# Degree one-hots in 16-bit with columns innermost, and z_out rows by one-hot products

## The chip, the cores and the metric

The kernel runs on one core of one Trainium2 chip. The metric is device time in microseconds of one execution. Its engines are TensorE (PE, with PEld for its weight loads), VectorE (DVE), ScalarE (ACT), GpSimd (POOL) and SyncE (SP); DMA transfers are issued from SP, ACT and POOL.

## What is computed

A two-layer graph network over 6250 nodes with 256 features and 200,000 edges. The part that matters here is the first layer's graph step:

```python
in_deg = jnp.minimum(segment_sum(ones, dst, num_segments=6250), 511)
out_deg = jnp.minimum(segment_sum(ones, src, num_segments=6250), 511)
edge_proj = edge_attr @ W_sum + b_sum
sum3d = segment_sum(edge_proj, src, num_segments=6250)
cent_term, vor_term = sigmoid(...), sigmoid(...)
return x + z_in[in_deg] + z_out[out_deg] + cent_term + vor_term + sum3d
```

Beside it stands an attention ("mix") over the same nodes. A feed-forward, a second graph step that gathers by edge, a second mix and a mixture of experts follow; the change does not touch them.

## The kernel before, in words

The nodes are 50 tiles (NT) of 125 rows (P); R holds their features. The edges lie on 128 partitions in 1563 columns.

**Ranking (to about 499 us).** DVE works out where each edge's attribute row goes when edges are sorted by source. As soon as the first columns are ranked, POOL begins the scatter: one indirect DMA a column (L734) writes 128 rows of 129 numbers (the attributes and the source's number) into one of three arrays in HBM. Columns 0 to 1099 go to rows_by_src_a, to 1449 to rows_by_src_b, the rest to rows_by_src_c. The attributes come through a ring of three slots of 11 columns, loaded by SP; POOL casts the keys of 11 columns into each slot (L722). POOL runs the whole scatter in program order, beside all that follows.

**Degree counts (499 to 1158 us).** A node's number is split into a high digit (42 values) and a low digit (150 values). For 12 columns at a time, 131 groups for the sources and 131 for the targets, DVE compares the low digits with 0 to 149 (L760) and the high digits with 0 to 41 (L763) and writes both one-hots as bf16 into one of three slots of `hots`. The table `numbers` that both are compared with is fp32 in PSUM. PE then makes four products a group (L1129), three columns each, whose sum counts degrees; the low one-hots are the moving operand, 450 numbers that lie one behind the other.

**Front chain (1158 to 1639 us).** The counts go through HBM to come back by tile; then follow layer statistics, the terms, attention, and the mix that is added to R, the last by DVE alone.

**z_in (1639 to 1757 us).** For each tile PE spreads the degrees over 128 partitions (L1224), DVE makes a one-hot of 4 x 125 columns (L975), PE multiplies it with the table z_in in four pieces (L1235; an fp32 matmul is two records), and DVE adds the result to R (L968).

**Windows of a and b (1771 to 2236 us).** DVE clears the sum `acc`. ACT then loads windows of 768 sorted rows; for each DVE makes a one-hot of the keys (L1006), PE multiplies (L1246), and DVE adds the product to its block of `acc` (L999). There are 234 windows of a and 108 of b. ACT does not load a window before the scatter is far enough: before windows 0, 9, 18, ... of a it waits for ring parts 106, 107, 108, ... (part n ends with column 11 (n + 1)), and before those of b for all columns of a and b. The section ends with a barrier of all engines, so it also waits for the last scattered column.

**Windows of c and z_out (2236 to 2339 us).** 88 windows of 384 rows (L1329, L1370, L1315). Beside them POOL gathers z_out rows by the out-degree, one indirect DMA a tile (L1299), and DVE adds them to R (L1321), one every second window from the tenth and the rest at the end. Then the summed attributes are projected and added.

Of the kernel before, what the change touches and what calls it, by code (L numbers as in the profile page):

```python
# [23 lines left out]
P = 125  # L24
# [81 lines left out]
def program(nc, a, out):  # L106
# [265 lines left out]
    win1_base = sbuf(s12, "win1_base", [128, NW1])  # L372
    z_idx = sbuf(s12, "z_idx", [128, NT], I32)
    src_f, dst_f = XT[:, 0 * EC:1 * EC], XT[:, 1 * EC:2 * EC]
# [14 lines left out]
    with ExitStack() as ctx:  # L389
# [36 lines left out]
        def _(sp):  # L426
# [20 lines left out]
            sp.wait_ge(x_in, 32)  # L447
            sp.wait_ge(pads_set, 8)

        @block.gpsimd  # L450
        def _(pool):
# [13 lines left out]
            pool.memset(ones[:], 1.0).then_inc(iotas, 1)  # L465
            pool.memset(z_idx[:], 0).then_inc(pads_set, 1)

# [78 lines left out]
    with s01, ExitStack() as ctx:  # L546
# [9 lines left out]
        ZC = MAX_DEGREE // 128  # L556
        z_table = w_qkv[:, 0:ZC * D]
        deg_row = sbuf(ctx, "deg_row", [NT, P])
        lane_i, lane, z_base = sbuf(ctx, "lane_i", [128, 1], I32), sbuf(ctx, "lane", [128, 1]), sbuf(ctx, "z_base", [128, ZC])
# [6 lines left out]
        digits = ((sbuf(ctx, "src_high", [Q, EC], BF16), sbuf(ctx, "src_low", [Q, EC], BF16)), (dst_digits[:, 0:EC], dst_digits[:, EC:2 * EC]))  # L566
        hots = sbuf(ctx, "hots", [Q, SLOTS * STEP], BF16)
        xn = hots[0:P, 0:4 * D].bitcast(F32)
        cv = hots[0:P, 4 * D:12 * D].bitcast(F32)
# [30 lines left out]
        pctx = psum(ctx, "pctx", 1)  # L600
        numbers = pctx[:, 0, 0:LOW]
        zeros = ptr[:].rearrange("p b c -> p (b c)")
# [5 lines left out]
        weights_in, mix_w_in, v_ones = sem("weights_in"), sem("mix_w_in"), sem("v_ones")  # L608
        lanes, z_in, deg_spread, z_hot_ready, z_ready, z_added = (sem(s) for s in ("lanes", "z_in", "deg_spread", "z_hot_ready", "z_ready", "z_in_added"))

        def z_hot(t):
# [131 lines left out]
        def _(dve):  # L743
# [100 lines left out]
            for which, deg in ((0, deg_out), (1, deg_in)):  # L844
                ch.step(dve.tensor_copy(deg[:], ptr[0:P, which, 0:NT]))
            ch.step(dve.tensor_scalar(z_idx[0:P, :], deg_out[:], float(MAX_DEGREE - 1), None, ALU.min))
            by_target = by_tile[:, ABREAST * P:2 * ABREAST * P]
            ch.step(dve.tensor_tensor(deg_row[:], by_target[:, 0:P], by_target[:, P:2 * P], ALU.add))
            ch.step(dve.tensor_tensor(deg_row[:], deg_row[:], by_target[:, 2 * P:3 * P], ALU.add))
            ch.step(dve.tensor_scalar(deg_row[:], deg_row[:], float(MAX_DEGREE - 1), None, ALU.min))  # L850
            dve.wait_ge(lanes, 1)
# [113 lines left out]
            def add_z(t):  # L965

                dve.wait_ge(z_ready, t + 1)
                dve.tensor_tensor(Rt(t), Rt(t), pqkv[0:P, t % 4, 0:D], ALU.add).then_inc(z_added, 1)  # L968
# [11 lines left out]
            add_z(NT - 1)  # L980
            falls = dve.value_load(unsorted[0:1, 0:1], min_val=0, max_val=E)
# [34 lines left out]
        def _(act):  # L1016
# [105 lines left out]
        def _(pe):  # L1122
            def count(which):
                for t, (c, width) in enumerate(GROUPS):
                    n = t + which * len(GROUPS)
                    o = n % SLOTS * STEP
                    pe.wait_ge(onehot_ready, n + 1)
                    for j in range(0, width, ABREAST):
                        mm = pe.matmul(pqkv[0:ABREAST * HI, which, 0:ABREAST * LOW], hots[:, o + LO + j * HI:o + LO + (j + ABREAST) * HI],  # L1129
                                       hots[:, o + j * LOW:o + (j + ABREAST) * LOW], start=(c + j == 0), stop=True, skip_group_check=True)  # L1130
                    mm.then_inc(counted_to, 1)
# [88 lines left out]
            def spread_degrees(t):  # L1220

                if t >= 2:
                    pe.wait_ge(z_hot_ready, t - 1)
                pe.matmul(ptr[:, t % 2, 0:P], ident[0:NT, t:t + 1].to_broadcast([NT, 128]), deg_row[:], start=True, stop=True).then_inc(deg_spread, 1)  # L1224

            pe.wait_ge(z_in, 16)
            pe.wait_ge(o_read, NT)
            spread_degrees(0)
            spread_degrees(1)
            for t in range(NT):  # L1230
                pe.wait_ge(z_hot_ready, t + 1)
                if t >= 4:
                    pe.wait_ge(z_added, t - 3)
                for c in range(ZC):
                    mm = pe.matmul(pqkv[0:P, t % 4, 0:D], z_hot(t)[:, c * P:(c + 1) * P], z_table[:, c * D:(c + 1) * D], start=(c == 0), stop=(c == ZC - 1))  # L1235
                mm.then_inc(z_ready, 1)
                if t + 2 < NT:
                    spread_degrees(t + 2)
            pe.wait_ge(z_added, NT)

# [19 lines left out]
    with s12, ExitStack() as ctx:  # L1260
# [4 lines left out]
        w_sum = sbuf(ctx, "w_sum", [128, D])  # L1265
        ZU, Z_FROM = 12, 10
        z_rows = sbuf(ctx, "z_rows", [128, ZU * D])
# [3 lines left out]
        z_rows_in = [sem(f"z_rows_in{u}") for u in range(ZU)]  # L1271
        z_added = sem("z_added")
        wsum_in, hot_ready, win_summed, acc_done, y_ready, y_added = (
# [18 lines left out]

        @block.gpsimd
        def _(pool):
            def gather_z(t):
                if t >= ZU:
                    pool.wait_ge(z_added, t - ZU + 1)
                u = t % ZU
                pool.indirect_dma_start(z_rows[:, u * D:(u + 1) * D], None, a["L0_gnn_z_out"],  # L1299
                                        bass.IndirectOffsetOnAxis(ap=z_idx[:, t:t + 1].bitcast(U32), axis=0)).then_inc(z_rows_in[u], 16)  # L1300

            for t in range(NT):
                gather_z(t)

        @block.vector
        def _(dve):
# [9 lines left out]

            def add_z_out(t):

                u = t % ZU
# [3 lines left out]
            blocks, turns = [], 0  # L1323
            for g in range(NWC + 2):
# [12 lines left out]
                if g >= Z_FROM and (g - Z_FROM) % 2 == 0 and turns < NT:  # L1337
                    add_z_out(turns)
                    turns += 1
            for t in range(turns, NT):  # L1340
                add_z_out(t)

            dve.wait_ge(z_added, NT)

# [1388 lines left out]
```

## Time and profile before

| | us |
|---|---|
| median of 3 runs (5555.29 to 5561.64) | 5555.67 |
| the profiled execution | 5546.67 |
| its span | 5544.9 |
| DVE / PE / POOL busy | 3509.0 / 3886.7 / 3440.2 |

One execution was recorded by the hardware's profiler. A row of a view by stretch gives the busy time of each engine in it, in us, with the number of instructions in brackets, then the granted share of TensorE's clock, the mean busy share of the 16 DMA engines and what they moved. A row of a timeline gives the start, the duration, the engine, the line, the operation and what it writes and reads; an instruction's start may lie before the end of the one ahead of it on the same engine, since they are pipelined, so a rate is read from start to start. An instruction that lies across a cut is counted on both sides.

### The profile page before, as it was taken

Reading aid. Unit: us, or ns where it says so; the run is one execution under the profiler, and the core shown is the slowest. Engines: PE = TensorE matmul, PEld = TensorE weight load, DVE = VectorE, ACT = ScalarE, POOL = GpSimd, SP = SyncE. Lnnn points to the kernel's source line nnn. Section 1 sums busy time; section 2 is a strip of 40 time slices with the busy share of each in tenths; the row PEclk is TensorE's granted clock in tenths of the full one; section 3 lists DMA queues with packets and bytes.
Section 4 is the critical chain, followed back from the end, with each engine's and each line's share of the span. In section 5 each row is a group of like instructions: output and inputs, shape, how many; then the busy total and the mean of one; then the engine's idle time right before and its main releaser. Section 6 shows DMA issues by size and latency. Waiting matters only on the chain. (4 is left out here: it accounts for less than half of the span.)

```text
span 5544.9 us, 60193 instructions
## 1 busy us (share of the span) xinstructions
PE 3886.7 (70%) x16766; PEld 2845.0 (51%) x16766; DVE 3509.0 (63%) x6937; ACT 807.5 (15%) x1994; POOL 3440.2 (62%) x3634
## 2 busy tenths in 40 slices
PE   0003666648948999789977777777667767667995
PEld 0001222214647999668854444444444444456884
DVE  8998999985475888862446656665344344374114
ACT  8600000033310000032220000000000000041331
POOL 2777777777787666301147777777777777502552
PEclk9999999999979999999988877778888787768997
DMA  5333333333335999610043333334333333222225
GB/s 133 104 102 98 104 104 104 104 100 103 104 90 171 375 377 372 197 20 1 4 119 104 105 103 104 104 104 106 105 106 106 106 105 105 77 75 73 73 72 176
DMA packets 580264, 665.25 MB, mean 120 GB/s; under 512 B 197588, under 2 KB 442644, under 8 KB 579694
## 3 DMA queue, kind: packets, MB, share of 16 engines
q0 software_dynamic: 138240, 344.36, 20.8%
q1 hardware_dynamic: 290984, 172.04, 11.4%
q10 hardware_dynamic: 150726, 145.11, 7.9%
q8 instruction: 143, 2.34, 0.2%
q14 instruction: 171, 1.40, 0.1%
HBM read 521.17 MB, written 140.06 MB: 119 GB/s over the span
## 5 line engine op out<-in xcount | busy, mean ns | idle before, releaser
L1864 POOL DMA_INDIRECT rows<-projected_rows,pw_in x1564 | 1497.8, 958 | 550.3 <-issue 474.1
L2121 PE MATMUL pg<-rows,hot 128*125 x3328 | 1133.0, 480 | 551.8 <-SPq L1848 467.9
L734 POOL DMA_INDIRECT rows_by_src_a<-ring,pos_src x1100 | 1078.7, 981 | 319.8 <-issue 304.9
L2121 PEld LDWEIGHTS pg<-rows,hot 128*125 128x125 f32 x3328 | 713.7, 231 | 952.8 <-issue 851.9
L1876 DVE TENSOR_TENSOR agg<-agg,pg 125x256 f32 x832 | 348.9, 419 | 859.9 <-PE pg L2121 857.3
L1129 PE MATMUL pqkv<-hots 128*126 128x450 bf16 x1042 | 458.4, 595 | 213.3 <-DVE hots L763 213.3
L1246 PE MATMUL pqkv<-hots,XT 128*128 128x125 f32 x4104 | 462.4, 276 | 16.6 <-DVE hots L1006 16.5
L1246 PEld LDWEIGHTS pqkv<-hots,XT 128*128 128x128 f32 x4104 | 461.0, 192 | 18.2 <-issue 15.7
L1950 DVE SCALAR_TENSOR_TENSOR hot<-pw_in,m_block_first,g_numbers 128x250 f32<-128x250 f32 x832 | 392.3, 472 | 98.8 <-issue 46.4
L1129 PEld LDWEIGHTS pqkv<-hots 128*126 128x126 bf16 x1042 | 194.0, 217 | 478.2 <-DVE hots L763 402.5
L734 POOL DMA_INDIRECT rows_by_src_b<-ring,pos_src x350 | 372.8, 1065 | 101.7 <-issue 96.9
L1006 DVE SCALAR_TENSOR_TENSOR hots<-XT,win_base,iota_f 128x750 f32<-128x750 f32 x342 | 340.6, 996 | 27.5 <-DMA XT<-rows_by_src_a 21.6
L760 DVE TENSOR_TENSOR hots<-pctx,src_low 128x1800 bf16<-128x1800 f32 x131 | 262.3, 2002 | 0.0
L760 DVE TENSOR_TENSOR hots<-pctx,XT 128x1800 bf16<-128x1800 f32 x131 | 262.2, 2001 | 0.0
L272 PE MATMUL pqkv<-d_cnt,lower 128*128 128x50 f32 x4 | 1.3, 435 | 361.7 <-DVEq L237 361.7
L2591 DVE TENSOR_TENSOR XT<-e_py,e_b 128x256 f32<-128x256 f32 x112 | 47.5, 424 | 326.5 <-PE e_py L2657 326.5
L2560 POOL DMA_INDIRECT moe_results<-XT,e_row_to x112 | 120.2, 1073 | 159.7 <-DVE XT L2591 155.9
L2646 PE MATMUL e_ph<-XT 128*128 128x256 f32 x896 | 204.2, 381 | 2.4 <-ACT XT L2607 1.2
L2657 PE MATMUL e_py<-e_w,XT 128*128 x896 | 202.5, 379 | 0.0
L1509 POOL TENSOR_SCALAR agg<-agg,deg 125x256 f32<-125x256 f32 x50 | 46.1, 925 | 245.7 <-PE f_py L1717 245.6
L2552 POOL DMA_INDIRECT XT<-moe_rows,e_row_from x112 | 108.4, 968 | 137.4 <-SPq L2524 103.6
L272 PEld LDWEIGHTS pqkv<-d_cnt,lower 128*128 128x128 f32 x4 | 1.0, 310 | 362.4 <-DVEq L237 362.4
(499 smaller groups left out, 6347.1 us busy)
## 6 DMA issues: line engine op xcount, KB each, us to landing
ring<-in_edge_attr SPq DMA_DIRECT2D x142, 704.0 KB
XT<-rows_by_src_a ACTq DMA_DIRECT2D x234, 387.0 KB, 6.6
XT<-rows_by_src_b ACTq DMA_DIRECT2D x108, 387.0 KB, 6.3
rows<-projected_rows,pw_in POOLq DMA_INDIRECT x1564, 2.7
rows_by_src_a<-ring,pos_src POOLq DMA_INDIRECT x1100
win<-rows_by_src_c SPq DMA_DIRECT2D x88, 193.5 KB, 3.8
XT<-moe_results SPq DMA_DIRECT2D x25, 448.0 KB
e_w<-in_L_ffn_W SPq DMA_DIRECT2D x16, 512.0 KB
```

Of the source, the lines that this page charges most:

```text
L734: pool.indirect_dma_start(rows_a_d if c < CA else rows_b_d if c < CB else rows_c_d, bass.IndirectOffsetOnAxis(ap=pos_src[:, c:c + 1].bitca ...
L760: dve.tensor_tensor(hots[:, o:o + width * LOW].rearrange("p (c n) -> p c n", c=width), numbers[:, 0:LOW].unsqueeze(1).to_broadcast([Q, wid ...
L1006: dve.scalar_tensor_tensor(out=a_hot(g).rearrange("p (r n) -> p r n", r=R1), in0=keys.unsqueeze(2).to_broadcast([128, R1, P]), scalar=win1 ...
L1129: mm = pe.matmul(pqkv[0:ABREAST * HI, which, 0:ABREAST * LOW], hots[:, o + LO + j * HI:o + LO + (j + ABREAST) * HI], hots[:, o + j * LOW:o ...
L1246: mm = pe.matmul(pqkv[:, g % 4, 0:P], a_win(g)[:, r * (ED + 1):r * (ED + 1) + ED], a_hot(g)[:, r * P:(r + 1) * P], start=(r == 0), stop=(r ...
L1864: pool.indirect_dma_start(rows[:, (2 * (g % RU) + r) * D:(2 * (g % RU) + r + 1) * D], None, proj_d, bass.IndirectOffsetOnAxis(ap=pairs_of( ...
L1876: dve.tensor_tensor(tile, tile, pg[0:P, bank, 0:D], ALU.add).then_inc(acc_done, 1)
L1950: dve.scalar_tensor_tensor(out=hot[:, (s % 4) * 2 * P:(s % 4 + 1) * 2 * P].rearrange("p (r n) -> p r n", r=2), in0=keys.unsqueeze(2).to_br ...
L2121: mm = pe.matmul(pg[0:P, s % 4, 0:D], hot[:, ((s % 4) * 2 + r) * P:((s % 4) * 2 + r + 1) * P], rows[:, bass.ds(row_of[g] + r * D, D)], sta ...
L2560: pool.indirect_dma_start(moe_y_d, bass.IndirectOffsetOnAxis(ap=row_to[:, V * t + v:V * t + v + 1].bitcast(U32), axis=0), yw[:, (V * u + v ...
L2646: mm = pe.matmul(ph[:, m, 0:MW], w1s[:, (2 * (t % 2) + k) * EXP_H + m * 128:(2 * (t % 2) + k) * EXP_H + (m + 1) * 128], xT[:, (2 * (t % 2) ...
L2657: mm = pe.matmul(py[:, v, 0:D], hT[:, (t % 2 * NH + m) * MW + v * 128:(t % 2 * NH + m) * MW + (v + 1) * 128], w2[:, bass.ds((e * NH + m) * ...
```

## The change

Three things. The low one-hots are written with the 12 columns innermost and the 150 values outside; the table they are compared with is bf16 in SBUF (in XT), each value 12 times over, and the matmul reads its 450 moving numbers at a distance of 12. The high one-hots stay as they were, with a small fp32 table in PSUM. The out-degree rows are also made for all nodes as a row by tile, and the z loop runs 100 turns, 50 with z_in and 50 with z_out, whose table is loaded beside the first. The gathers of z_out, their buffers and their adds leave the section of the c windows.

```diff
-        z_table = w_qkv[:, 0:ZC * D]
-        deg_row = sbuf(ctx, "deg_row", [NT, P])
+        deg_rows = sbuf(ctx, "deg_rows", [NT, 2 * P])
...
+        z_tables = w_qkv[:, 0:ZC * D], hots[:].bitcast(F32)[:, 2 * ZC * P:2 * ZC * P + ZC * D]
...
-        numbers = pctx[:, 0, 0:LOW]
+        numbers = XT[:, 7 * EC:8 * EC].bitcast(BF16)[:, 0:LO].rearrange("p (n c) -> p n c", c=GROUP)
+        small_numbers = pctx[:, 0, 0:HI]
...
+        def low_hots(o):
+
+            return hots[:, o:o + LO].rearrange("p (n c) -> p n c", c=GROUP)
...
-                    dve.tensor_tensor(hots[:, o:o + width * LOW].rearrange("p (c n) -> p c n", c=width),
-                                      numbers[:, 0:LOW].unsqueeze(1).to_broadcast([Q, width, LOW]),
-                                      low[:, c:c + width].unsqueeze(2).to_broadcast([Q, width, LOW]), ALU.is_equal)
+                    dve.tensor_tensor(low_hots(o)[:, :, 0:width], numbers[:, 0:LOW, 0:width],
+                                      low[:, c:c + width].unsqueeze(1).to_broadcast([Q, LOW, width]), ALU.is_equal)
                     dve.tensor_tensor(hots[:, o + LO:o + LO + width * HI].rearrange("p (c n) -> p c n", c=width),
-                                      numbers[:, 0:HI].unsqueeze(1).to_broadcast([Q, width, HI]),
+                                      small_numbers.unsqueeze(1).to_broadcast([Q, width, HI]),
...
-            ch.step(dve.tensor_copy(numbers[:, 0:128], iota_f[:]))
-            ch.step(dve.tensor_scalar(numbers[:, 128:LOW], iota_f[:, 0:LOW - 128], 128.0, None, ALU.add))
+            ch.step(dve.tensor_copy(small_numbers, iota_f[:, 0:HI]))
+            ch.step(dve.tensor_copy(numbers[:, 0:128, :], iota_f[:].unsqueeze(2).to_broadcast([Q, 128, GROUP])))
+            ch.step(dve.tensor_scalar(numbers[:, 128:LOW, :], iota_f[:, 0:LOW - 128].unsqueeze(2).to_broadcast([Q, LOW - 128, GROUP]), 128.0, None, ALU.add))
...
-            for t in range(NT):
+            for t in range(2 * NT):
                 dve.wait_ge(deg_spread, t + 1)
...
-            load_rows(act, z_table, a["L0_gnn_z_in"]).then_inc(z_in, 16)
+            for table, name in zip(z_tables, ("z_in", "z_out")):
+                load_rows(act, table, a["L0_gnn_" + name]).then_inc(z_in, 16)
...
-                        mm = pe.matmul(pqkv[0:ABREAST * HI, which, 0:ABREAST * LOW], hots[:, o + LO + j * HI:o + LO + (j + ABREAST) * HI],
-                                       hots[:, o + j * LOW:o + (j + ABREAST) * LOW], start=(c + j == 0), stop=True, skip_group_check=True)
+                        mm = pe.matmul(pqkv[0:ABREAST * HI, which, 0:ABREAST * LOW].rearrange("p (c n) -> p c n", c=ABREAST),
+                                       hots[:, o + LO + j * HI:o + LO + (j + ABREAST) * HI],
+                                       low_hots(o)[:, :, j:j + ABREAST].rearrange("p n c -> p c n"),
+                                       start=(c + j == 0), stop=True, skip_group_check=True)
...
-            pe.wait_ge(z_in, 16)
+            pe.wait_ge(z_in, 32)
...
-            for t in range(NT):
+            for t in range(2 * NT):
                 pe.wait_ge(z_hot_ready, t + 1)
...
-            for t in range(NT):
-                gather_z(t)
...
-            def add_z_out(t):
-
-                u = t % ZU
-                dve.wait_ge(z_rows_in[u], 16 * (t // ZU + 1))
-                dve.tensor_tensor(Rt(t), Rt(t), z_rows[0:P, u * D:(u + 1) * D], ALU.add).then_inc(z_added, 1)
```

## Rows read from the trace of the kernel before

**Rows 1.** The page's first part: busy us, share of the span, instructions

```profile
PE 3886.7 (70%) x16766; PEld 2845.0 (51%) x16766; DVE 3509.0 (63%) x6937; ACT 807.5 (15%) x1994; POOL 3440.2 (62%) x3634
```

**Rows 2.** Busy by stage: stretch, PE, PEld, DVE, ACT, POOL, clock, DMA, GB/s

```profile
499.00:1158.00 659.00, 456.84 (x1039) 193.44 (x1040) 659.00 (x524) 0.00 (x0) 508.88 (x564) 1.00 0.36 103
1158.00:1639.00 481.00, 317.53 (x1235) 206.59 (x1233) 311.19 (x741) 159.55 (x406) 377.96 (x387) 0.92 0.35 101
1639.00:1757.00 118.00, 117.29 (x496) 86.15 (x496) 56.96 (x100) 0.00 (x0) 91.18 (x101) 0.98 0.36 101
1757.00:1771.00 14.00, 0.00 (x0) 0.00 (x0) 5.68 (x3) 0.00 (x0) 10.80 (x13) 0.68 0.58 151
1771.00:2087.00 316.00, 313.67 (x2777) 312.60 (x2778) 276.27 (x465) 0.00 (x0) 217.86 (x217) 0.99 1.03 376
2087.00:2236.00 149.00, 148.76 (x1329) 148.42 (x1327) 130.17 (x221) 0.00 (x0) 88.78 (x89) 1.00 0.96 349
2236.00:2339.00 103.00, 73.90 (x532) 66.39 (x532) 81.50 (x228) 0.00 (x0) 53.16 (x50) 0.97 0.75 235
```

**Rows 3.** Busy time by stretch of the scatter (L734) alone

```profile
0.00:499.00 499.00, 307.04 (x311) 1.00 0.42 111
499.00:1158.00 659.00, 498.83 (x517) 1.00 0.36 103
1158.00:1639.00 481.00, 368.83 (x355) 0.92 0.35 101
1639.00:1757.00 118.00, 89.47 (x93) 0.98 0.36 101
1771.00:2087.00 316.00, 209.43 (x199) 0.99 1.03 376
2087.00:2207.00 120.00, 86.23 (x82) 1.00 1.03 376
```

**Rows 4.** Timeline of one group of the degree count

```profile
799.96 2.01 DVE L760 TENSOR_TENSOR hots<-pctx,src_low 128x1800 bf16<-128x1800 f32 x1
800.08 1.76 PE L1129 MATMUL pqkv<-hots 128*126 128x450 bf16 x4 [0.77 <-DVE hots L763]
...
801.24 0.97 POOL L734 DMA_INDIRECT rows_by_src_a<-ring,pos_src  x1 [0.30 <-issue]
801.89 0.66 DVE L763 TENSOR_TENSOR hots<-pctx,src_high 128x504 bf16<-128x504 f32 x1
802.49 2.01 DVE L760 TENSOR_TENSOR hots<-pctx,src_low 128x1800 bf16<-128x1800 f32 x1
```

**Rows 5.** Groups by line and shape: count, busy us, mean ns, idle before

```profile
L1129 PE MATMUL pqkv<-hots 128*126 128x450 bf16 x1042 | 458.4, 595 | 213.3 <-DVE hots L763 213.3
...
L788 DVE TENSOR_SCALAR XT<-hi_src,iota_f 128x844 bf16<-128x844 bf16 x50 | 23.9, 480 | 1.7
```

**Rows 6.** Timeline of DVE in the z_in steps

```profile
1643.43 0.74 DVE L975 SCALAR_TENSOR_TENSOR hots<-ptr,lane,z_base 128x500 f32<-128x500 f32 x1
...
1645.77 0.74 DVE L975 SCALAR_TENSOR_TENSOR hots<-ptr,lane,z_base 128x500 f32<-128x500 f32 x1
```

**Rows 7.** Timeline in the mix: a scattered column beside DVE's additions

```profile
1595.10 2.93 POOL L734 DMA_INDIRECT rows_by_src_b<-ring,pos_src  x1 [0.30 <-issue]
...
1595.70 1.49 DVE L956 TENSOR_TENSOR XT<-XT,gamma 125x1280 f32<-125x1280 f32 x1
```

**Rows 8.** Timeline in the windows: a scattered column beside a one-hot

```profile
2000.13 1.00 DVE L1006 SCALAR_TENSOR_TENSOR hots<-XT,win_base,iota_f 128x750 f32<-128x750 f32 x1 [0.61 <-DMA XT<-rows_by_src_a]
2000.23 1.73 POOL L734 DMA_INDIRECT rows_by_src_b<-ring,pos_src  x1 [0.30 <-issue]
```

**Rows 9.** Waits from 1771 to 2236: us in total, times, longest

```profile
POOL ring L722 <- DMA ring<-in_edge_attr: 48.3, 13, 6.9
```

**Rows 10.** z_out's additions: their group, and the last ten by the timeline

```profile
L1321 DVE TENSOR_TENSOR R<-R,z_rows 125x256 f32<-125x256 f32 x50 | 20.2, 419 | 0.0
...
2335.49 3.44 DVE L1321 TENSOR_TENSOR R<-R,z_rows 125x256 f32<-125x256 f32 x10
```

More of the change, by code:

```diff
@@ L372, in program @@
     win1_base = sbuf(s12, "win1_base", [128, NW1])
-    z_idx = sbuf(s12, "z_idx", [128, NT], I32)
     src_f, dst_f = XT[:, 0 * EC:1 * EC], XT[:, 1 * EC:2 * EC]
@@ L447, in _ @@
             sp.wait_ge(x_in, 32)
-            sp.wait_ge(pads_set, 8)
         @block.gpsimd
@@ L465, in _ @@
             pool.memset(ones[:], 1.0).then_inc(iotas, 1)
-            pool.memset(z_idx[:], 0).then_inc(pads_set, 1)
         @block.vector
@@ L845, in _ @@
                 ch.step(dve.tensor_copy(deg[:], ptr[0:P, which, 0:NT]))
[L846 to L850, printed above, removed]
+            for which in range(2):
+                row, of_node = deg_rows[:, which * P:(which + 1) * P], by_tile[:, which * ABREAST * P:(which + 1) * ABREAST * P]
+                ch.step(dve.tensor_tensor(row, of_node[:, 0:P], of_node[:, P:2 * P], ALU.add))
+                ch.step(dve.tensor_tensor(row, row, of_node[:, 2 * P:3 * P], ALU.add))
+            ch.step(dve.tensor_scalar(deg_rows[:], deg_rows[:], float(MAX_DEGREE - 1), None, ALU.min))
             dve.wait_ge(lanes, 1)
@@ L967, in add_z @@
                 dve.wait_ge(z_ready, t + 1)
-                dve.tensor_tensor(Rt(t), Rt(t), pqkv[0:P, t % 4, 0:D], ALU.add).then_inc(z_added, 1)
+                dve.tensor_tensor(Rt(t % NT), Rt(t % NT), pqkv[0:P, t % 4, 0:D], ALU.add).then_inc(z_added, 1)
             dve.wait_ge(lanes, 2)
-            for t in range(NT):
+            for t in range(2 * NT):
                 dve.wait_ge(deg_spread, t + 1)
@@ L979, in _ @@
                     add_z(t - 1)
-            add_z(NT - 1)
+            add_z(2 * NT - 1)
             falls = dve.value_load(unsorted[0:1, 0:1], min_val=0, max_val=E)
@@ L1223, in spread_degrees @@
                     pe.wait_ge(z_hot_ready, t - 1)
-                pe.matmul(ptr[:, t % 2, 0:P], ident[0:NT, t:t + 1].to_broadcast([NT, 128]), deg_row[:], start=True, stop=True).then_inc(deg_spread, 1)
-            pe.wait_ge(z_in, 16)
+                which, of_tile = 1 - t // NT, t % NT
+                pe.matmul(ptr[:, t % 2, 0:P], ident[0:NT, of_tile:of_tile + 1].to_broadcast([NT, 128]), deg_rows[:, which * P:(which + 1) * P], start=True, stop=True).then_inc(deg_spread, 1)
+            pe.wait_ge(z_in, 32)
             pe.wait_ge(o_read, NT)
@@ L1234, in _ @@
                 for c in range(ZC):
-                    mm = pe.matmul(pqkv[0:P, t % 4, 0:D], z_hot(t)[:, c * P:(c + 1) * P], z_table[:, c * D:(c + 1) * D], start=(c == 0), stop=(c == ZC - 1))
+                    mm = pe.matmul(pqkv[0:P, t % 4, 0:D], z_hot(t)[:, c * P:(c + 1) * P], z_tables[t // NT][:, c * D:(c + 1) * D], start=(c == 0), stop=(c == ZC - 1))
                 mm.then_inc(z_ready, 1)
-                if t + 2 < NT:
+                if t + 2 < 2 * NT:
                     spread_degrees(t + 2)
-            pe.wait_ge(z_added, NT)
+            pe.wait_ge(z_added, 2 * NT)
             for g in range(NWA + NWB):
@@ L1265, in program @@
         w_sum = sbuf(ctx, "w_sum", [128, D])
-        ZU, Z_FROM = 12, 10
-        z_rows = sbuf(ctx, "z_rows", [128, ZU * D])
         pw = psum(ctx, "pw", 4)
@@ L1270, in program @@
         win_in = [sem(f"win_in{s}") for s in range(U)]
-        z_rows_in = [sem(f"z_rows_in{u}") for u in range(ZU)]
-        z_added = sem("z_added")
         wsum_in, hot_ready, win_summed, acc_done, y_ready, y_added = (
@@ L1291, in _ @@
                 load(i)
[L1293 to L1297, printed above, removed]
-                u = t % ZU
-                pool.indirect_dma_start(z_rows[:, u * D:(u + 1) * D], None, a["L0_gnn_z_out"],
-                                        bass.IndirectOffsetOnAxis(ap=z_idx[:, t:t + 1].bitcast(U32), axis=0)).then_inc(z_rows_in[u], 16)
-            for t in range(NT):
-                gather_z(t)
         @block.vector
@@ L1315, in add @@
                 dve.tensor_tensor(tile, tile, pw[:, bank, 0:P], ALU.add).then_inc(acc_done, 1)
-            def add_z_out(t):
-                u = t % ZU
-                dve.wait_ge(z_rows_in[u], 16 * (t // ZU + 1))
-                dve.tensor_tensor(Rt(t), Rt(t), z_rows[0:P, u * D:(u + 1) * D], ALU.add).then_inc(z_added, 1)
-            blocks, turns = [], 0
+            blocks = []
             for g in range(NWC + 2):
@@ L1336, in _ @@
                     add(g - 2, (g - 2) % 4, blocks[(g - 2) % 8])
[L1337 to L1343, printed above, removed]
             def row_stats(t):
```

## Prediction

> **What bounds the kernel now.** I read the page's first part [rows 1], then busy times by stage, cut where the loops of the code begin and end [rows 2], then the scatter alone over the same cuts [rows 3], then timelines of single turns. [rows 1] names no bound: no engine is busy over 70%. By stage it is clear. In the degree count (499 to 1158) DVE is busy all 659 us, PE 457 [rows 2]. Then come 481 us of normalisation, attention and mix, 118 us of z_in steps at PE's pace, 14 us for clearing the sum and the first window's landing, and the windows, 234 of part a and 108 of part b, at PE's pace: 316 / 234 = 1.35 us each. The next section (2236 to 2339) goes mostly by DVE. Beside all this POOL scatters 1563 columns: 517 in the 659 us of the count, 1.275 us each, ending at about 2207 [rows 3]. So it is hidden, but only by 2236 - 2207 = 29 us, and the windows wait for it: window 0 for column 1177, nine more for every 11 columns, the last of part a for column 1452. Now 311 + 517 + 355 = 1183 columns are out by 1639 [rows 3] and windows start at 1771, so this gate costs nothing. The question is what happens when DVE gets out of the way.
>
> **Low one-hots.** One group is now two DVE compares, start to start 801.89 - 799.96 = 1.93 us and 802.49 - 801.89 = 0.60 [rows 4], 262 groups, 659 / 262 = 2.52 us. The low compare gets 16-bit operands, both in SBUF, innermost step one. No row has such an instruction. From above: it stays at 1.93. From below: the 16-bit compare with one tensor operand takes 480 ns for 844 elements [rows 5], 0.57 ns each, so 1800 take 1.02 us; with a second operand I expect no less. I take 1.0, nearest to that row, since half the bytes per operand should halve the 1.03 ns an element of now. (The Trainium skill, VectorE: DVE Perf Modes, "Mode 2×_1P", gives tensor_tensor two 16-bit results a cycle: 1800 / 1.92 = 0.94 us and a start; an estimate from that page, the same sum.) A group is then 1.0 + 0.6 = 1.6 us. PE has to follow: four matmuls span 1.76 us [rows 4], one is recorded as 0.595 long [rows 5], so they start (1.76 - 0.595) / 3 = 0.39 us apart, 1.55 a group: cover of 0.05 us, so 1.6 stands. The stage: 262 x 1.6 = 419, plus about 2 us to write the wider table, ends at 920 in place of 1158: -238 us on the front chain.
>
> **z_out steps.** 50 more turns of one spread, one one-hot, eight matmuls, one add: 1645.77 - 1643.43 = 2.34 us a turn [rows 6], +117 us, and 0.5 us for the two or three extra small row sums. POOL keeps its rate beside such turns, 93 columns in 118 us [rows 3]. The one wait that grows is PE's, for both tables in place of one, and every z turn stands behind it: the second load is issued by ScalarE right behind the first, after the attention outputs, and DVE's mix, which runs until 1639, covers it; bare it would cost one load's landing, about 8 us by the first window's [rows 2]. Windows could begin at 1771 - 238 + 117 = 1650.
>
> **What the faster compare does to the scatter.** Until now one compare operand lies in PSUM, and the scatter beside it takes 0.97 us [rows 4]. Where DVE reads two SBUF tensors it does not: in the mix a column starts at 1595.10, DVE's tensor_tensor ends at 1597.19, and 0.84 us later, at 1598.03, the column is done [rows 7]; in a window the one-hot ends at 2001.13 and the column, begun at 2000.23, at 2001.96 [rows 8]. So a column reads its numbers some 0.1 us in, waits there until DVE's instruction ends, and then needs 0.84. These rows are fp32. The Trainium skill (SBUF — State Buffer, "Who interferes with whom") puts it as any VectorE instruction with two SBUF inputs contending with a GpSimd one that reads SBUF; that rule speaks against this change. I take it that the 16-bit compare holds POOL too. Then the beat is: released at the end of a low compare, 0.84 to finish, 0.3 to the next issue, 0.1 to its read, 1.25 us; but the next low compare began at 0.60 and ends at 1.60. One column a group, 1.6 us, in place of 1.275.
>
> **The sum.** Column by column, from [rows 3]: 311 by 499; 262 in the stage to 920: 573. The next 481 us give 355 as now: 928 at 1401. The z stage, 118 + 117 = 235 us at 1.275: 1112 at 1636. Column 1177 needs 65 more: 1719. So the windows wait from 1650 to 1719, and start at 1727 with the landing (14 less 5.7 of DVE [rows 2]). From there the scatter sets the pace: 25 gates of 11 columns. Under windows a column takes 316 / 199 = 1.59 us, of which 48.3 us in all are waits for attributes that land late [rows 9] while DMA is at 1.03 of its share [rows 2]; free it takes 1.275. Nine windows fill 12.2 us of a gate's time: 11 columns take 14.0 (never slowed) to 16.5 (slowed as now in those 12.2 us). I take 15.5, as DMA then has pauses: 25 x 15.5 = 388, column 1452 at 2107. Then nine windows and part b, 117 x 1.35 = 158 plus 8 landing: 2273; and the last 111 columns at 120 / 82 = 1.46 us, 162: 2269. Section end at 2274 against 2236: **+38 us**.
>
> **Gathers removed.** The next section loses 50 gathers on POOL, which nothing else waits for, and 50 adds on DVE, 20.2 us by duration, ten of them (3.44 us) alone at its end [rows 10]. DVE is busy 81.5 of the 103 us [rows 2], so some of the other 16.8 only becomes waiting for PE: -4 to -20 us, I take -14.
>
> Net +38 - 14 = **+24 us**. The profiled execution took 5546.67 us (span 5544.9), 9 below the median of the runs, 5555.67; the time asked is one of runs, so I add to the median: **5580 us**. With 14.0 to 16.5 a gate and -4 to -20 it is 5536 to 5615. A difference under 0.2% (11 us) can't be told from none.
>
> **Rivals.**
> *The port is free (faster).* If a 16-bit compare doesn't hold POOL's read, the scatter has 311 + 421 / 1.275 = 641 columns at 920, 1180 at 1636, so the gate is open at 1650. Paced from there, column 1452 comes at 1650 + 24 x 15.5 = 2022, the windows end at 2022 + 8 + 158 = 2188: -48, and -14 after: 5494. It decides below about 1.45 us a column: then the gain is over 11 us. For it: no row shows a 16-bit pair, and the 480 ns compare is from the ranking, where columns still average 307.04 / 311 = 0.99 us [rows 3, 5]. Against: that compare reads a single tensor, and both kinds of fp32 instruction that read two hold POOL [rows 7, 8].
> *TensorE's strided operand.* The moving columns now lie 24 bytes apart; no row has that. If a matmul takes twice its 0.39 us, a group is 3.1 us, the stage 814: z ends at 2029, windows start at 2043 with the scatter ahead (two columns a group), end at 2043 + 342 x 1.355 = 2506: +270 - 14, 5812. For it: PE's cover is 0.05 us a group. Against: PE idles a third of the stage now [rows 2]. (The Trainium skill, Advanced Engine Details and Errata, "SBUF Cachelines": lines of 16 bytes, and full speed for accesses that hit one line again; here every column is in another line. By that rule some loss comes, and this case is its result if the loss is a factor of two.)
> *It doesn't do what it says.* If the low compare stays at 1.93 us, DVE still sets 2.53 us a group, POOL gets one column in each, 573 at 1164, column 1177 at 1963, end at 2518: +282 - 14, 5824.
>
> **Chances.** Forecast (16-bit at two an element step, POOL held, PE keeping up) 0.58; port free or half free 0.20; strided operand or slow compare 0.22. The range takes the forecast, the free port, and of the last only strided losses up to about 2.0 us a group (held POOL, one column in each: +105 us more): 5485 to 5690. Of the forecast's own spread a tenth lies under -11 and a fifth within 11. Faster: 0.06 + 0.20 = 0.26; same 0.13; slower 0.61.
>
> **What would show it.** Low compare: L760's line with a mean near 1.0 us. PE: groups start every 1.6 us; if L1129's matmuls lie back to back over 0.4 us apart, the stride costs. POOL: scatter durations of 1.3 us in place of 0.97 in the count, some 262 columns in 421 us. Gate: PE idle between the last z step and the first window, and idle once in nine windows after. If windows run unbroken from 1650, the free port is right. The next section should be near 89 us.

## The result, and the profile after

| | before | after |
|---|---|---|
| median of 4 runs, us | 5556.85 (5555.29 to 5561.64) | 5826.0 (5822.77 to 5828.95) |
| span of the profiled execution, us | 5544.9 | 5823.3 |
| degree count, us | 658 (502 to 1160) | 820 (502 to 1322) |
| z steps, us | 117 (1639 to 1757) | 235 (1804 to 2039) |
| first window to section end of a and b, us | 465 (1771 to 2236) | 464 (2052 to 2517) |
| next section up to its projections, us | 100 (2236 to 2336) | 91 (2516 to 2607) |

The change makes the kernel slower: ratio 1.0478, interval 1.0465 to 1.0491, 269 us. The two profiled executions lie 278 us apart. By stages it is +163 to the end of the count, +2 for the front chain, +117 for the z steps, -1 for the windows, and some -9 and -3 for the next section and its projections, some 269 together. The other 10 us lie behind them, in 3173 us and 3183 that no part of the change touches; they are not explained.

The page's first part of the kernel after, which answers to [rows 1]: PE has 456 us more, DVE 174 less.

```profile
PE 4342.3 (75%) x17266; PEld 2941.8 (51%) x17266; DVE 3335.2 (57%) x6989; ACT 808.3 (14%) x1994; POOL 3541.0 (61%) x3583
```

Busy time by stage of the kernel after, cut at its own stages, columns as in [rows 2]:

```profile
501.00:1322.00 821.00, 819.51 (x1042) 212.89 (x1042) 440.41 (x524) 0.00 (x0) 668.74 (x571) 1.00 0.29 84
1322.00:1803.00 481.00, 316.58 (x1231) 206.55 (x1230) 310.94 (x740) 159.67 (x406) 378.22 (x387) 0.92 0.35 100
1803.00:2039.00 236.00, 234.60 (x996) 172.16 (x996) 115.15 (x201) 0.00 (x0) 182.55 (x201) 0.99 0.37 104
2039.00:2052.00 13.00, 0.00 (x0) 0.00 (x0) 5.50 (x2) 0.00 (x0) 9.93 (x11) 0.57 0.57 149
2052.00:2369.00 317.00, 314.24 (x2785) 313.52 (x2786) 277.46 (x465) 0.00 (x0) 198.34 (x197) 0.99 1.01 366
2369.00:2517.00 148.00, 147.46 (x1321) 147.27 (x1319) 129.71 (x220) 0.00 (x0) 0.00 (x0) 1.00 0.85 282
2517.00:2608.00 91.00, 70.60 (x531) 65.68 (x532) 66.23 (x176) 0.00 (x0) 0.00 (x0) 0.94 0.67 194
```

The first row holds most of the loss. In the count DVE was busy in all of 659 us; now it is busy 440 of 821, and PE 819.5. Both kernels have the same 1042 matmuls there, so one now takes 821 / 1042 = 0.79 us. PE has become the bound, and the stage is longer than with the slow compare. The z steps run at PE's pace as before, 235 us for 100 turns. The windows take what they took, 317 + 148, so nothing holds them.

Groups by line in the count. The same code has other line numbers than before: L1132 is the matmul of L1129 in [rows 5], L762 the low compare of L760, L736 the scatter of L734.

```profile
L1132 PE MATMUL pqkv<-hots 128*126 128x450 bf16 x1042 | 819.9, 965 | 13.9 <-DVE hots L764 13.9
...
L762 DVE TENSOR_TENSOR hots<-XT,src_low 128x1800 bf16<-128x1800 bf16 x130 | 142.5, 1096 | 184.0 <-PE pqkv L1132 184.0
```

What changed in idle time: PE no longer waits for DVE (13.9 us, where [rows 5] has 213.3), and the low compare, 1.10 us in place of 2.01, waits for PE to give a slot back.

Timeline of one group of the count, which answers to [rows 4]:

```profile
799.11 8.83 PE L1132 MATMUL pqkv<-hots 128*126 128x450 bf16 x11
801.69 1.10 DVE L762 TENSOR_TENSOR hots<-XT,src_low 128x1800 bf16<-128x1800 bf16 x1 [1.46 <-PE pqkv L1132]
802.07 1.57 POOL L736 DMA_INDIRECT rows_by_src_a<-ring,pos_src  x1 [0.30 <-issue]
802.71 0.68 DVE L764 TENSOR_TENSOR hots<-pctx,src_high 128x504 bf16<-128x504 f32 x1
803.94 0.97 POOL L736 DMA_INDIRECT rows_by_src_a<-ring,pos_src  x1 [0.30 <-issue]
804.84 1.09 DVE L762 TENSOR_TENSOR hots<-XT,src_low 128x1800 bf16<-128x1800 bf16 x1 [1.46 <-PE pqkv L1132]
```

A group lasts 804.84 - 801.69 = 3.15 us, four matmuls, (8.83 - 0.965) / 10 = 0.786 us apart without a gap. The scatter shows the hold: the column begun at 802.07 ends at 803.64, 0.85 us behind the end of the low compare at 802.79; the next one meets only the high compare, which reads one operand in PSUM, and takes 0.97. Two columns leave in each group, 1.57 us apart on average.

The scatter alone by stretch, which answers to [rows 3]:

```profile
501.00:1322.00 821.00, 637.02 (x524) 1.00 0.29 84
1322.00:1803.00 481.00, 368.98 (x354) 0.92 0.35 100
1803.00:2039.00 236.00, 178.79 (x184) 0.99 0.37 104
2052.00:2369.00 317.00, 190.89 (x181) 0.99 1.01 366
2369.00:2517.00 148.00, 0.00 (x0) 1.00 0.85 282
```

It is slower and yet hidden: 524 columns in 821 us, but the chain ahead of the windows has become so long that column 1177, for which window 0 waits, is out at 1783, while PE ends the z steps at 2039, and the last column is out at 2336, 180 us before the section ends.

### The profile page after: what moved, and what is told of

Read it like the earlier page. It is cut to its first block and busy times, and to the rows that moved or that the text cites. A ratio compares the mean times of both kernels' runs of the same rounds, so it can differ in the third digit from the quotient of the medians.

```text
span 5823.3 us, 61294 instructions
## 1 busy us (share of the span) xinstructions
PE 4342.3 (75%) x17266; PEld 2941.8 (51%) x17266; DVE 3335.2 (57%) x6989; ACT 808.3 (14%) x1994; POOL 3541.0 (61%) x3583
## 5 line engine op out<-in xcount | busy, mean ns | idle before, releaser
L2098 PE MATMUL pg<-rows,hot 128*125 x3328 | 1108.7, 472 | 580.8 <-SPq L1825 489.9
L736 POOL DMA_INDIRECT rows_by_src_a<-ring,pos_src x1100 | 1211.6, 1101 | 319.5 <-issue 304.5
L1132 PE MATMUL pqkv<-hots 128*126 128x450 bf16 x1042 | 819.9, 965 | 13.9 <-DVE hots L764 13.9
L1132 PEld LDWEIGHTS pqkv<-hots 128*126 128x126 bf16 x1042 | 212.9, 204 | 620.7 <-issue 456.5
L736 POOL DMA_INDIRECT rows_by_src_b<-ring,pos_src x350 | 362.8, 1037 | 101.6 <-issue 96.8
L762 DVE TENSOR_TENSOR hots<-XT 128x1800 bf16<-128x1800 bf16 x131 | 143.4, 1094 | 189.5 <-PE pqkv L1132 189.5
L762 DVE TENSOR_TENSOR hots<-XT,src_low 128x1800 bf16<-128x1800 bf16 x131 | 143.3, 1094 | 185.5 <-PE pqkv L1132 185.4
```

What stands on the lines that cost most here:

```text
L736: pool.indirect_dma_start(rows_a_d if c < CA else rows_b_d if c < CB else rows_c_d, bass.IndirectOffsetOnAxis(ap=pos_src[:, c:c + 1].bitca ...
L762: dve.tensor_tensor(low_hots(o)[:, :, 0:width], numbers[:, 0:LOW, 0:width], low[:, c:c + width].unsqueeze(1).to_broadcast([Q, LOW, width]) ...
L1132: mm = pe.matmul(pqkv[0:ABREAST * HI, which, 0:ABREAST * LOW].rearrange("p (c n) -> p c n", c=ABREAST), hots[:, o + LO + j * HI:o + LO + ( ...
L2098: mm = pe.matmul(pg[0:P, s % 4, 0:D], hot[:, ((s % 4) * 2 + r) * P:((s % 4) * 2 + r + 1) * P], rows[:, bass.ds(row_of[g] + r * D, D)], sta ...
```

## The experiments

All edits are shown against the kernel after, and lines are left out where `...` stands.

**Two theories.** *Stride*: a matmul whose moving numbers lie 24 bytes apart costs twice one whose numbers lie together, and that is all of the count's loss. *Clock*: the matmuls were slow because PE ran at its lower level. Apart from both stands the *port*: that the 16-bit compare with two SBUF operands holds POOL, which the long chain now hides. A time without an interval is that of one run; with one it is a median of several.

### The parts by themselves

e4_z_alone leaves the count as before and takes the 100 z turns; e5_count_alone takes the new count and leaves the gathers of z_out.

```diff
 # e4_z_alone
-                    dve.tensor_tensor(low_hots(o)[:, :, 0:width], numbers[:, 0:LOW, 0:width], ...
+                    dve.tensor_tensor(hots[:, o:o + width * LOW].rearrange("p (c n) -> p c n", c=width), ...
 # e5_count_alone
-            for t in range(2 * NT):
+            for t in range(NT):
```

> The kernel before with the second part of the change alone: z_out by 50 more one-hot turns, no gathers; the count as before. Theory (with the count as before the front chain ends last, so 50 turns at 2.33 us are paid in full and the next section gives back 10 to 14): windows start near 1888, end near 2353, time 5556 + 117 - 12 = 5661. Rival (the turns hide behind the scatter): 5545 to 5560.

> The kernel before with the first part of the change alone: 16-bit low one-hots with 12 columns innermost, read by TensorE at 24 bytes; z_out by gathers as before. Theory (the two parts add up, as both lie on the chain that ends last): the count lasts 820 us in place of 659, windows start at 1771 + 163 = 1934, the time is 5551 + 163 = 5714 us, and with z alone (+99) the two make the whole change (+269). Rival (the parts overlap): 5640 or less.

e4_z_alone: 5650.39 us, ratio 1.0178 (1.0161 to 1.0195), +99 against the 5551.0 beside it. Its z steps and its next section by stage:

```profile
1641.00:1876.00 235.00, 234.44 (x996) 172.03 (x996) 114.24 (x200) 0.00 (x0) 181.49 (x202) 0.99 0.35 101
...
2348.00:2441.00 93.00, 72.39 (x554) 67.38 (x552) 67.04 (x180) 0.00 (x0) 0.00 (x0) 0.96 0.64 189
```

The z part costs its 117 us (118 to 235), and the next section gives 10 back, 93 for 103; by the two profiled executions the whole is +104, by the medians +99. e5_count_alone: 5716.4, ratio 1.0288 (1.0271 to 1.0305), +161 against 5555.3; its count is that of the kernel after:

```profile
501.00:1322.00 821.00, 819.84 (x1042) 211.18 (x1042) 439.95 (x524) 0.00 (x0) 668.36 (x572) 1.00 0.29 84
```

99 + 161 = 260 of the 269, and each of the three is uncertain by 7 to 10 us: the parts add up, and hardly act on each other.

### The stride by itself

e1_together keeps the 16-bit compare with both operands in SBUF and three columns innermost, each set of three by itself, so that a matmul's 450 numbers lie one behind the other; the product is turned where it is copied from PSUM. e3_six_bytes has the same storage, but the matmul reads one column after the other, 6 bytes apart. The sum of the prediction, PE following included, is the sum for e1.

```diff
-            return hots[:, o:o + LO].rearrange("p (n c) -> p n c", c=GROUP)
+            return hots[:, o:o + LO].rearrange("p (s n c) -> p s n c", n=LOW, c=ABREAST)
 # e1_together
-                                       low_hots(o)[:, :, j:j + ABREAST].rearrange("p n c -> p c n"),
+                                       hots[:, o + j * LOW:o + (j + ABREAST) * LOW],
 # e3_six_bytes
+                                       low_hots(o)[:, j // ABREAST].rearrange("p n c -> p c n"),
```

> The changed kernel, with the low one-hots stored three columns at a time (150 values by 3 columns, one product's operand together), so that a matmul reads its 450 moving numbers one behind the other; its product comes out value by value and is turned when it is copied from PSUM. DVE's compares stay 16-bit, both operands in SBUF. Theory (the 24-byte distance is what made TensorE slow): matmuls start 0.37 to 0.39 us apart in place of 0.785, the count lasts about 420 us in place of 820, then the scatter holds the windows back: about 5580 us. Rival 1 (something else in the stage holds TensorE, say DVE's writes into the same buffer): the count stays near 820 us and the time near 5826. Rival 2 (only TensorE mattered, and POOL is not held by the compare): about 5494 us, with columns 1.275 us apart in the count; the first theory wants 1.6.

> As e1_together in storage, but the matmul reads the three columns one after another, 150 numbers each at a distance of 6 bytes, as the changed kernel does at 24. Theory a (the loss comes with how far apart the numbers lie, several in a short stretch still being cheap): matmuls 0.37 to 0.45 us apart, time near that of e1_together, 5580. Theory b (any step other than one costs the same): 0.785 us apart, the count 820 us, time near 5826.

e1_together: 5666.21 us, ratio 1.0202 (1.0185 to 1.0219); e3_six_bytes: 5665.59, ratio 1.0212 (1.0195 to 1.0229). By stage the count of e1, and two stretches in it (the first with the clock granted at half, 1.2 GHz, the second at full):

```profile
502.00:998.00 496.00, 329.17 (x1042) 145.24 (x1042) 495.44 (x523) 0.00 (x0) 420.14 (x284) 0.81 0.23 69
...
528.00:533.00 5.00, 4.22 (x10) 1.76 (x10) 5.00 (x7) 0.00 (x0) 4.21 (x3) 0.50 0.08 26
535.00:537.00 2.00, 1.07 (x6) 0.55 (x5) 2.00 (x3) 0.00 (x0) 1.67 (x2) 1.00 0.10 33
```

and from its timeline the matmuls of these stretches, then a compare with the column beside it:

```profile
528.80 5.51 PE L1133 MATMUL pqkv<-hots 128*126 128x450 bf16 x12 [0.48 <-DVE hots L765]
...
536.43 0.98 PE L1133 MATMUL pqkv<-hots 128*126 128x450 bf16 x4 [0.93 <-DVE hots L765]
...
599.27 1.39 DVE L763 TENSOR_TENSOR hots<-XT,src_low 128x1800 bf16<-128x1800 bf16 x1
599.91 1.60 POOL L736 DMA_INDIRECT rows_by_src_a<-ring,pos_src  x1 [0.30 <-issue]
600.59 0.67 DVE L765 TENSOR_TENSOR hots<-pctx,src_high 128x504 bf16<-128x504 f32 x1
601.18 1.39 DVE L763 TENSOR_TENSOR hots<-XT,src_low 128x1800 bf16<-128x1800 bf16 x1
```

Taken one by one, three of the matmuls in the first of these rows start at 529.23, 529.61 and 529.98, and three at full clock at 536.43, 536.67 and 536.87. With the numbers together a matmul goes every 0.374 us at half clock and every 0.19 at full, behind the first of a group; the count takes 496 us, and DVE is its bound again. So the stride made the 0.785. The same stretches in e3, its timeline at full and then at half clock:

```profile
533.70 1.42 PE L1133 MATMUL pqkv<-hots 128*126 128x450 bf16 x4 [0.49 <-DVE hots L765]
...
537.51 5.57 PE L1133 MATMUL pqkv<-hots 128*126 128x450 bf16 x12 [0.34 <-DVE hots L765]
```

Four matmuls span 1.42 us in place of 0.98 (starts at 534.04, 534.34 and 534.65, 0.30 us apart): 6 bytes cost too, and only at full clock; at half it is 0.374 as for e1. The time is e1's, as DVE sets the pace in both.

What e1 also shows: a group is 601.18 - 599.27 = 1.91 us and not 1.6, since the compare over rows of three numbers has 600.59 - 599.27 = 1.32 us to the start of the high compare, where the change's own rows of twelve have 1.02 (802.71 - 801.69). And the column issued at 599.91 ends at 601.51, 0.85 us behind the compare: one column in each group, 1.9 us each. Over 262 groups that is 262 x 0.31 = 81 us, most of the 86 by which e1's 5666 us miss the 5580 expected.

### The port by itself

e2_together_psum is e1 with one difference: the 16-bit table is copied to PSUM, so the low compare reads one operand from SBUF.

```diff
+        numbers = pctx[:, 0, 64:64 + LOW * ABREAST // 2].bitcast(BF16).rearrange("p (n c) -> p n c", c=ABREAST)
...
+            ch.step(dve.tensor_copy(pctx[:, 0, 64:64 + LOW * ABREAST // 2], XT[:, 7 * EC:7 * EC + LOW * ABREAST // 2]))
```

> As e1_together, but the 16-bit table that the low digits are compared with lies in PSUM (copied there as words), so that the compare reads one operand from SBUF. Theory (POOL is held by a DVE instruction with two SBUF operands): columns leave 1.275 us apart in the count, column 1177 some 85 us earlier than in e1_together, and the time is 60 to 85 us under e1_together, near 5500. Rival (the port has nothing to do with it): columns 1.6 us apart and the time of e1_together. Side case: if a 16-bit operand in PSUM brings the compare back to 1.9 us, the count lasts 660 us and the time is near 5660, with columns at 1.275.

5524.66 us, ratio 0.9953 (0.9936 to 0.9969): faster than before, 141 under e1, though 25 over the 5500 expected, as its groups last 1.9 us too. Its groups by line in the count:

```profile
L737 POOL DMA_INDIRECT rows_by_src_a<-ring,pos_src x389 | 376.6, 968 | 113.1 <-issue 107.9 <-POOL ring L725 0.3
...
L764 DVE TENSOR_TENSOR hots<-pctx,XT 128x1800 bf16<-128x1800 bf16 x130 | 180.7, 1390 | 0.0
```

against e1's row of the scatter:

```profile
L736 POOL DMA_INDIRECT rows_by_src_a<-ring,pos_src x261 | 397.4, 1523 | 76.1 <-issue 72.6 <-POOL ring L724 3.6
```

The compare is the same to a nanosecond or two (1390 and 1389), the column takes 968 ns for 1523, and 389 are out in the stage for 261. In e1 the z steps end at about 1717 and window 0 stands until column 1177 is out at 1800; in e2 it is out at 1634, before the z steps end at 1710, and the windows begin at 1722. Of e1's 152 us more (by profiles), 86 are this later start and 63 the windows' slower gates (556 us for 493).

### The clock

e7_warm puts 160 products of 128 x 128 in fp32 on PE ahead of the count, so that the count's start falls into full clock.

```diff
+            for i in range(160):
+                pe.matmul(ptr[:, i % 2, 0:128], lower[:], ident[:], start=True, stop=True)
             count(0)
```

> The changed kernel with 160 extra fp32 matmuls of 128 x 128 ahead of the count, whose product nobody reads, so that TensorE comes into the count at its upper clock if that will rise. Theory a (the distance costs time in the reading of the operand, whatever the clock): 0.785 us a matmul from the first, whichever clock is granted. Theory b (it costs cycles, about 2.1 of the 1.2 GHz clock a number): 0.39 us while the clock is at 2.4 GHz and 0.785 at 1.2 GHz. The time stays near 5826 plus at most the extra matmuls that aren't hidden, under 40 us, with a.

5835.79 us in one run. By stage, a stretch at full clock and the rest of the count at half:

```profile
527.00:531.00 4.00, 4.00 (x6) 0.77 (x5) 1.31 (x2) 0.00 (x0) 3.24 (x4) 1.00 0.41 91
...
560.00:1346.00 786.00, 786.00 (x1000) 203.99 (x998) 418.71 (x498) 0.00 (x0) 639.71 (x549) 0.50 0.29 85
```

```profile
517.75 8.76 PE L1142 MATMUL ptr<-ident,lower 128*128 128x128 f32 x77
526.35 14.32 PE L1132 MATMUL pqkv<-hots 128*126 128x450 bf16 x18
```

Behind the extra work, which ended at 526, the clock stays granted at full until 531 and then falls to half. (This 1.00 is on record from 493 us on. The extra records bear it out: 128 numbers each, 8.76 us for 77, 0.11 us, while the z steps of the kernel after, at 1.00, take 0.216 for 256.) The first 18 strided matmuls lie across the change, (14.32 - 0.965) / 17 = 0.786 us apart; the first six, at full clock, start from 526.35 to 530.26, 0.78 apart, and the 1000 later ones go every 0.786. The clock makes no difference to these matmuls; that theory falls.

### How far apart

e8_six_columns_psum stores six columns innermost (12 bytes apart) with the table in PSUM. e6_z_apart is e4 with the z products' 256 fp32 numbers read 32 bytes apart and turned back by DVE's add: a stride where the operand has four bytes.

```diff
 # e8_six_columns_psum
+            return hots[:, o:o + LO].rearrange("p (s n c) -> p s n c", n=LOW, c=HALF)
 # e6_z_apart
-                    mm = pe.matmul(pqkv[0:P, t % 4, 0:D], z_hot(t)[:, c * P:(c + 1) * P], z_tables[t // NT][:, c * D:(c + 1) * D], start=(c == 0), stop=(c == ZC - 1))
+                    mm = pe.matmul(pqkv[0:P, t % 4, 0:D].rearrange("p (b a) -> p b a", b=8), z_hot(t)[:, c * P:(c + 1) * P], z_tables[t // NT][:, c * D:(c + 1) * D].rearrange("p (a b) -> p b a", b=8), start=(c == 0), stop=(c == ZC - 1))
```

> As e2_together_psum, but six columns innermost, so that rows are of even length for DVE and TensorE reads at a distance of 12 bytes. DVE: with rows of three the compare went every 1.30 us from start to start; if an odd row costs a half-empty step, rows of six take 1.0 us (recorded 1.09 in the changed kernel, where rows are of 12); if not, 1.30. TensorE, theory a (1.75 ns for each 16 bytes touched, three quarters of one a number): 0.59 us a matmul, 2.36 a group, the count 618 us, windows at 1844, near 5609 us. Theory b (cheap as long as two numbers fall into 16 bytes): 0.37 us or less, DVE sets 1.6 us a group, near 5520 us.

> As e4_z_alone, but in the z turns the fp32 table is read at a distance of 32 bytes (32 numbers, eight times), its product comes out in that order, and DVE's addition turns it back. This puts a strided operand into a stretch where the granted clock is recorded as 1.00. Theory a (TensorE pays some 1.75 ns for each stretch of 16 bytes that it touches, as 0.785 us for 450 numbers at 24 bytes and 0.303 at 6 bytes say): 256 numbers cost 0.446 us a record in place of 0.213, a turn 4.1 us in place of 2.33, 100 turns +175 us, near 5825 us. Theory b (a clock effect: at full clock the distance costs nothing): 5650 us.

e8: 5612.1 us in one run. Its count by stage:

```profile
502.00:1122.00 620.00, 620.00 (x1042) 210.86 (x1040) 436.83 (x522) 0.00 (x0) 478.93 (x530) 1.00 0.36 103
```

620 / 1042 = 0.595 us a matmul. e6: 5837.77 us in one run. PE's timeline of one z turn in it:

```profile
1896.26 3.93 PE L1235 MATMUL pqkv<-hots 128*125 128x256 f32 x8
```

and in the kernel after, with the numbers together:

```profile
1897.28 1.99 PE L1241 MATMUL pqkv<-w_qkv,hots 128*125 128x256 f32 x8
```

Twice the time, for another type and another stage; behind the first of a turn the records start 0.462 us apart in e6 and 0.216 in the kernel after. Per number moved: 24 bytes apart 0.785 / 450 = 1.74 ns, 12 bytes 0.595 / 450 = 1.32, 6 bytes 0.303 / 450 = 0.67, fp32 at 32 bytes 0.462 / 256 = 1.80. One figure fits the four within some 3%, about 1.75 ns (1.74 to 1.80) for each stretch of 16 bytes that holds a number: a number at 24 or 32 bytes has one to itself, one at 12 three quarters, one at 6 three eighths (0.66). It is a fit to four distances, and it doesn't add to the time of numbers that lie together; the longer of the two counts. At half clock e3's numbers need 0.30 us by the fit, and its matmuls take 0.374, as those with the numbers together do.

### Both costs taken away

e9_two_columns_psum is e2 with two columns to a product (84 x 300, 1564 of them), so that the rows are even and the numbers still lie together. e10_windows_psum is e2 with the windows' one-hots reading their row of numbers from PSUM. e11_both is the two together.

```diff
 # e9_two_columns_psum
-HI, LOW, ABREAST = 42, 150, 3
+HI, LOW, ABREAST = 42, 150, 2
...
 # e10_windows_psum
-                                             in1=iota_f[:, 0:P].unsqueeze(1).to_broadcast([128, R1, P]),
+                                             in1=pctx[:, 0, 0:P].unsqueeze(1).to_broadcast([128, R1, P]),
```

> As e2_together_psum, but two columns to a product (six products of 84 x 300 a group in place of four of 126 x 450), so that storage is even for DVE and unbroken for TensorE at once. Theory (e2 lost 0.3 us a group to rows of three, and its front chain ends after the scatter's gate at 1634): a group 1.6 us, the count 420 us, windows from about 1650, where the scatter's pace takes over; the windows' end near 2188, about 5500 us. Rival (the scatter is already the bound in e2): windows start earlier but end near 2212 as in e2, 5520 to 5527 us.

> As e2_together_psum, but the windows' one-hots of parts a and b read the row of numbers that the keys are compared with from PSUM, so that DVE's instruction has one SBUF operand there too. Theory (the windows' own one-hots hold POOL, as the compare did): columns 1177 to 1452 take 1.3 to 1.4 us each in place of 1.48, column 1452 leaves before 2020 in place of 2042, then TensorE's windows bound: end near 2184, 5495 to 5505 us. Rival (under the windows the columns wait for DMA and not for the port): column 1452 stays near 2042 and the time near 5525.

> e9 and e10 together. Theory (scatter released in the windows and the windows ready at its gate): end of the windows near 2157, about 5470 us; where DMA holds (4.9 MB for every 11 columns), 2175 and 5490. Rival of e9 and e10 both: 5525 us.

| | us | ratio to before |
|---|---|---|
| e9_two_columns_psum | 5508.4 | 0.9925 (0.9909 to 0.9942) |
| e10_windows_psum | 5510.05 | 0.9925 (0.9908 to 0.9941) |
| e11_both | 5485.43 | 0.9884 (0.9867 to 0.99) |

All three undercut the kernel before. e9's count by stage: 414 us for the 419 that the prediction had summed up, with DVE as the bound.

```profile
501.00:915.00 414.00, 253.03 (x1561) 163.76 (x1562) 413.98 (x523) 0.00 (x0) 319.94 (x353) 1.00 0.36 103
```

Yet of the 82 us (496 to 414) only 16 reach the end: e9's windows begin at 1642, 80 us sooner than e2's, and end at 2192, some 23 sooner, since they stand at the gates of the scatter: PE is busy 491 of 550 us there, and column 1452 is out at 2022, 20 us sooner than in e2. Scattered columns under the windows and POOL's wait for attributes, from 1722 to 2212, in e2 by line and by waits:

```profile
L737 POOL DMA_INDIRECT rows_by_src_b<-ring,pos_src x205 | 222.6, 1086 | 59.7 <-issue 57.0 <-POOL ring L725 0.9
```

```profile
POOL ring L725 <- DMA ring<-in_edge_attr: 41.2, 11, 6.2
```

and in e10:

```profile
L737 POOL DMA_INDIRECT rows_by_src_b<-ring,pos_src x204 | 197.7, 969 | 59.3 <-issue 56.7
```

```profile
POOL ring L725 <- DMA ring<-in_edge_attr: 72.0, 19, 8.0
```

With the row in PSUM a column takes 969 ns in place of 1086, so the window's one-hot holds POOL too. 25 us go off these columns, 10 off those of c, and 31 come back as waits for late attributes. Column 1452 is out at 2033, between the 2020 of the theory and the 2042 of its rival, and the time falls by 15 us, so the share of port and of transfers in the windows stays open. e11_both is the fastest of all and beats the kernel before by 65 us; its windows end at 2181, near the 2175 expected for the case that transfers hold.

## Why the prediction was right or wrong

**The low compare: right.** 1.0 forecast; 1.10 by duration, 1.02 from its start to the next. (The 1.03 ns an element that the working names for the compare before is 1.93 / 1800 = 1.07; the forecast doesn't hang on it.)

**PE's cover: the step that failed.** "PE has to follow: four matmuls ... start (1.76 - 0.595) / 3 = 0.39 us apart, 1.55 a group: cover of 0.05 us, so 1.6 stands." The 0.39 was read from matmuls whose numbers lie together and kept for ones that read them 24 bytes apart. These take 0.785, and the same products with the numbers together 0.374 or less (e1); a group is 3.13 us and not 1.6, and the count 820 us and not 420. The stage was to give 238 us and took 163. The prediction had this as a rival and priced it: twice 0.39, a group of 3.1, stage 814, z end 2029, section end 2506, 5812; measured 3.13, 820, 2039, 2517 and 5826. It failed by its weight, 0.22 together with another case. That other case, a compare that stays slow, was summed to 5824 and lies nearer still: the time alone can't tell the two apart, the compare's 1.10 us and PE's 819.5 busy of 821 can. That the factor came out as two is partly luck: the strided matmul takes 0.785 at either clock, which is twice 0.374 but four times the 0.19 of full clock. What stood against it, that PE idles a third of the stage [rows 2], was slack at the old beat of 2.52 us; at the new beat of 1.6, by the prediction's own sum, 0.05 us was left. An edit that uses up another engine's slack can't count that slack as cover for a second edit.

**The size of the stride's loss.** The runs fit 1.75 ns for 16 bytes touched, as worked out above. The Trainium skill, Advanced Engine Details and Errata, "SBUF Cachelines", has lines of 16 bytes and a loss where each access is in another line, and the runs agree. The same section says that two hits on a line absorb the latency; at half clock e3 agrees (0.374 either way), at full clock the measurement decides otherwise: numbers 6 bytes apart hit a 16-byte stretch more than twice, and a matmul takes 0.30 us for 0.19.

**z_out steps: right.** +117 forecast, +117 in the whole change and in e4, and the second table's load shows nowhere.

**The hold of the scatter: mechanism right, then covered.** A column waits for the end of the 16-bit compare and needs 0.85 more, as forecast. At 3.13 us a group that is two columns, as the rival had it, and the chain ahead of the windows hides it. Where the group is short it costs more than was feared: e1 against e2, 141 us, where the forecast and its free port lay 86 apart. (The Trainium skill, SBUF — State Buffer, "Who interferes with whom", has two SBUF inputs of VectorE contending with GpSimd's reads; e1 and e2 agree, 1523 ns a column against 968.)

**The windows.** Window 0 at column 1177 was forecast at 1719; with PE in the way it never came to that wait. In e1 it did, at 1800, later by the 81 us that groups of 1.91 us cost over groups of 1.6; from there column 1452 took 393 us, where 25 gates of 15.5 made 388. With those 81 us the prediction's 5580 becomes 5661 for e1, which took 5666: behind the count its path holds.

**The next section.** -14 forecast; 103 us became 93 in e4 and 91 in the whole change, inside the -4 to -20.

**The free port.** Forecast at 5494; the kernels with a free port took 5525 with groups of 1.9 us and 5508 with 1.58. e9 is paced by the gates as forecast there: column 1452 was out at 2022, as summed, and the windows took 550 us for 538, from 1642 to 2192 where the sum had 1650 to 2188.

## What to carry to other kernels

A layout that halves one engine's time on an operand can double another's: price each operand by who reads it and at what distance, and take about 1.75 ns for every 16 bytes that a matmul's moving operand touches, as measured here at 6 to 32 bytes. Slack seen in a trace belongs to the beat of that trace, the time of one group; work out the other engine's time again at the new beat before it counts as cover. Ahead of a 16-bit compare beside a busy POOL, put one of its operands into PSUM: it ran as fast there, and POOL ran free.

## What was not expected of the hardware

- The strided matmul takes 0.786 us at full and at half clock alike (e7), while one whose numbers lie together takes 0.19 and 0.374 (e1).
- A 16-bit compare over rows of three numbers takes 1.32 us from its start to the next instruction's, over rows of twelve 1.02, for the same 1800 elements: (2 x 600) / (1800 / 2) = 1.33 times the steps, if each odd row ends in half a step. That reason is only argued. Not the number of rows makes it: e9's rows of two are more and shorter, and take 1.08 by duration against 1.39, as e8's rows of six take 1.09. Whether it is the odd length or that every second row starts at an odd place isn't told apart.
- The granted clock is shown as 1.00 in the count of the kernel before [rows 2], whose matmuls of 450 columns go every 0.374 us, which e1 has only at 0.50. The first change of the clock is on record at 1291 us there; a 1.00 ahead of it is not a measured one. Why the count before stayed at that pace was not tried.
